# Routing the zone feed-forward in two passes: 24 of 32 batch rows listed before the slots begin, the rest listed while they run, with idle products at the edges of the stages

## The chip, the cores and the metric

The kernel runs on one core of one Trainium2 chip. The metric is the device time of one execution in microseconds (us), as a median over runs. One core has five engines that each work through their own list of instructions in order and wait for each other on semaphores: TensorE (PE, with its weight loads shown as PEld), VectorE (DVE), ScalarE (ACT), GpSimd (POOL) and SyncE (SP), which issues most of the DMAs.

## What is computed

Two transformer layers on x of shape 32 x 64 x 128 (32 batch rows of 64 tokens, so 2048 tokens). Layer 0 is a linear attention, a cross attention to a context, and a feed-forward of 8 zones; layer 1 is a causal linear attention, an ensemble layer and a routed expert layer. The change touches the zone feed-forward of layer 0, which the reference writes like this:

```python
pooled = x.mean(axis=1)
h = jnp.tanh(pooled @ W1 + b1)
logits = h @ W2 + b2
probs = jax.nn.softmax(logits, axis=-1)
top_p, top_i = jax.lax.top_k(probs, TOP_K)
top_w = top_p / top_p.sum(axis=-1, keepdims=True)
...
for e in range(N_ZONES):
    z = jax.nn.gelu(x @ Wa[e]) @ Wb[e]
    zone_outputs = zone_outputs + z * w[:, e, None, None]
return x + zone_outputs
```

x here is the layer-normalised output of the cross attention. Each batch row goes as a whole to its 3 best zones, so a batch row's choice needs the mean over all its 64 tokens, and 32 x 3 = 96 pairs of batch row and zone have to be computed.

## The kernel before

The program is a row of stages. Between two stages every engine drains and raises an end semaphore, and every engine waits for all four of them (`ends`). Tokens lie in X as 16 tiles of 128 tokens, so a tile holds two batch rows. The stages that matter here are the cross attention (`tensor_cross`, `vector_cross`, `scalar_cross`, `pool_cross`), the zones (`tensor_zones`, `vector_zones`, `scalar_zones`, `pool_zones`, `pool_zone_slots`), and the layer stage that follows with the causal attention and the ensembles (`tensor_layer`).

The cross attention runs in 21 ticks, m = 0 to 20. In a tick each engine does one step for several tiles in flight: query for tile m-1, scores for m-2, the mix for m-3, the output for m-4, and the turn of the normed tile for the zones for m-5. That last step also writes `pooled`, the sum over the tokens of each batch row (`zone_lower`). So the last ticks (17 to 20) have only the end of the pipeline left.

The zones stage first routes (`tensor_zone_routes`, `vector_zone_routes`): router products on PE, Tanh on ACT, the three best zones, the place of each batch row in its zone and the lists on DVE in a chain of small operations, and last 12 small products on PE that write the lists. One slot holds two halves of 64 tokens that go to the same zone; there are ZSLOTS = 52 slots. Then the slots run as a pipeline over ticks: POOL picks the two halves of a slot from the normed tokens (`zone_pick`), PE widens (`zone_widen`, three products of 512 columns), ACT applies the Gelu, PE turns, ACT moves, PE narrows (`zone_narrow`), ACT weighs with the share (`zone_weigh`), PE turns back (`zone_y_turn`), and DVE adds both halves into YT (`zone_add_up`, two additions, the second after the first). In the same loop DVE makes gates for the ensembles (`gate_make`, two operations, in two of three ticks). After the slots PE turns YT back in 16 transposes and DVE adds them to X in four operations.

Before, the order of PE in one tick of the slots is: widen slot n, turn slot n-1, narrow slot n-2, turn back slot n-3.

The layer stage begins on PE with waits for weights, for constants made by DVE (`r_at["made"]`) and by POOL, and then six ticks of the causal attention alone (k = 0 to 5). In each of these ticks `keep_busy` issues twice two products of the identity with itself, whose result nobody reads.

## Time and profile before

| what | value |
|---|---|
| median of 3 runs | 728.74 us (726.47 to 729.27) |
| the profiled execution | 724.64 us |
| its span, first to last instruction | 723.3 us |
| mean granted TensorE clock | 0.958 of full speed |
| PE busy | 626.2 us, 87% of the span |
| DVE / ACT / POOL busy | 450.8 / 340.0 / 285.3 us |

The engines' busy shares are averages over stages with different limits. The chain of waits follows the work that ended last back from the end, so what stands in it in a stretch is what that stretch waited for. A timeline row gives start and duration in us, then engine, source line, operation, output and inputs, and in brackets how long the engine had been idle and whose result ended the idle time. The granted clock is 1.00 at 2.4 GHz and 0.50 at 1.2 GHz. An engine name with a q (PEldq, DVEq, POOLq) is that engine's sequencer, which reads instructions and registers ahead of the engine itself.

### The profile page before, as it was taken

How to read it: one execution, taken by the hardware profiler on the slowest of the kernel's cores; microseconds unless marked ns; L12 is line 12 of the kernel's file. 1: busy time of each engine (PE TensorE's matmuls, PEld its weight loads, DVE VectorE, ACT ScalarE, POOL GpSimd, SP SyncE). 2: the span in 40 equal slices, each digit the busy share in tenths (PEclk: the TensorE clock that was granted, in tenths of full speed). 3: DMA queues.
4: the chain of work that ended last, by engine and by line, in shares of the span. 5: the costliest groups of instructions: out<-in, count | busy, mean ns of one | idle time of the engine just before them, and what ended most of it. 6: DMA issues, size and time to landing. Idle time of an engine off the chain costs nothing.

```text
span 723.3 us, 20275 instructions
## 1 busy us (share of the span) xinstructions
PE 626.2 (87%) x6543; PEld 493.3 (68%) x6543; DVE 450.8 (62%) x1687; ACT 340.0 (47%) x814; POOL 285.3 (39%) x512
## 2 busy tenths in 40 slices
PE   5996999998469999996789999899977899999980
PEld 3665877777259999985568878687855566666660
DVE  5987899999324444433655667655756566665665
ACT  3644666656236666653445544352332244444440
POOL 3414655564422222213522122430715555555551
PEclk9999999999869999996999999999999899999995
DMA  8491000000099999917930000000112233333325
GB/s 208 89 326 34 22 22 18 18 19 16 1 176 135 162 160 140 154 24 204 372 126 1 2 1 3 16 16 1 48 38 62 64 80 86 81 83 85 80 73 182
DMA packets 86166, 61.96 MB, mean 86 GB/s; under 512 B 21056, under 2 KB 75968, under 8 KB 85936
## 3 DMA queue, kind: packets, MB, share of 16 engines
q1 hardware_dynamic: 81584, 54.01, 37.9%
q0 software_dynamic: 2528, 5.20, 2.0%
q10 hardware_dynamic: 1952, 1.45, 0.7%
q8 instruction: 57, 0.93, 0.6%
q14 instruction: 45, 0.37, 0.2%
HBM read 37.42 MB, written 23.22 MB: 84 GB/s over the span
## 4 chain that ended last, share of the span: by engine, by line
PE 51%; DVE 17%; issue 17%; POOL 8%; ACT 3%; DMA 3%; DVEq 1%; POOLq 0%; ACTq 0%; SPq 0%
PE banks L954 6%; PE banks L1846 5%; PE banks L1864 5%; PE banks L1847 5%; PE banks L946 3%; PE banks L1856 3%; POOL routed_rows L1768 3%; DVE top L756 2%; DVE pr L758 2%; PE banks L1313 2%; DVE tot L768 2%; POOL rstd L314 2%; DVE h L321 2%; PE banks L937 2%; PE banks L939 2%
## 5 line engine op out<-in xcount | busy, mean ns | idle before, releaser
L314 POOL TENSOR_TENSOR rstd<-ve,neghalf 128x1 f32<-128x1 f32 x80 | 44.9, 562 | 172.0 <-DVE ve L308 172.0
L1993 POOL DMA_INDIRECT answers<-yn,answer_at x47 | 49.2, 1047 | 65.9 <-DVE yn L1957 64.4
L1864 PEld LDWEIGHTS banks<-narrow_mem,ghid 128*128 128x128 f32 x376 | 50.3, 196 | 30.9 <-issue 30.8
L1106 DVE TENSOR_TENSOR YT<-YT,banks 128x64 f32 x104 | 23.0, 221 | 70.2 <-PE banks L962 62.7
L1313 PE MATMUL banks<-wpo,ghid 128*128 128x128 f32 x512 | 64.8, 280 | 0.0
L1931 DVE TENSOR_TENSOR ghid<-ghid,banks 128x512 f32<-128x512 f32 x47 | 32.3, 687 | 50.8 <-PE banks L1847 50.8
L1140 POOL CAST zx<-HT 128x128 fp32r x104 | 28.4, 297 | 86.5 <-PE banks L939 78.1
L1690 ACT ACTIVATE ghid<-banks 128x512 f32<-128x512 f32 x64 | 38.3, 598 | 50.8 <-PE banks L1302 47.6
L1313 PEld LDWEIGHTS banks<-wpo,ghid 128*128 128x128 f32 x512 | 60.5, 193 | 2.0 <-issue 0.5
L1864 PE MATMUL banks<-narrow_mem,ghid 128*128 x376 | 51.4, 281 | 8.5 <-DVE yn L1949 7.7
L321 DVE TENSOR_SCALAR h<-X,mv,rstd 128x128 f32<-128x128 f32 x80 | 41.7, 533 | 24.4 <-POOL rstd L314 23.5
L954 PE MATMUL banks<-narrow_mem,zhidT 128*128 x416 | 54.9, 275 | 0.0
L1014 ACT ACTIVATE zhidT<-banks 128x512 f32<-128x512 f32 x52 | 31.1, 597 | 41.9 <-PE banks L946 41.9
L1455 DVE SCALAR_TENSOR_TENSOR X<-banks,gate,X 128x128 f32<-128x128 f32 x128 | 35.9, 343 | 23.5 <-PE banks L1313 23.5
L954 PEld LDWEIGHTS banks<-narrow_mem,zhidT 128*128 128x128 f32 x416 | 50.5, 192 | 0.0
L1846 PE MATMUL banks<-w,hT 128*128 x94 | 49.7, 612 | 0.2 <-DVE stat L1464 0.2
L1847 PE MATMUL banks<-w,hT 128*128 x94 | 48.6, 599 | 0.0
L1892 ACT ACTIVATE hT<-banks 128x128 f32<-128x128 f32 x47 | 13.0, 277 | 72.5 <-PE banks L1839 72.5
L328 PE MATMUL banks<-consts,h 128*128 128x128 f32 x80 | 23.3, 315 | 27.0 <-DVE h L321 22.0
L826 ACT ACTIVATE pr<-pr 128x512 f32<-128x512 f32 x32 | 20.2, 630 | 40.5 <-DVE pr L758 40.2
L718 PE MATMUL banks<-wvo,ov 64*64 64x128 f32 x1024 | 33.2, 273 | 6.2 <-ACT ov L841 5.1
L673 PE MATMUL banks<-hT,wqk 128*128 128x128 f32 x256 | 32.5, 280 | 6.1 <-ACT hT L333 6.0
(279 smaller groups left out, 1620.3 us busy)
## 6 DMA issues: line engine op xcount, KB each, us to landing
routed_rows<-pad_row SPq DMA_DIRECT2D x1, 16576.5 KB, 116.1
w<-in_L_ffn_W SPq DMA_DIRECT2D x2, 4096.0 KB, 27.0
gb<-in_gamma_beta SPq DMA_DIRECT2D x47, 128.0 KB, 3.2
xg<-routed_rows SPq DMA_DIRECT2D x47, 64.5 KB
narrow_mem<-in_L_ffn_Wa SPq DMA_DIRECT2D x1, 2048.0 KB, 12.1
wpi<-in_proj_inT SPq DMA_DIRECT2D x1, 1024.0 KB, 18.3
ctxT<-in_ctxT SPq DMA_DIRECT2D x32, 32.0 KB, 2.2
ctxd<-in_ctx SPq DMA_DIRECT2D x32, 32.0 KB, 2.2
```

The costliest lines, as they stand in the source:

```text
L314: POOL.tensor_tensor(z.rstd[n % 2][:], z.ve[n % 2][:], neghalf[:, 0:1], ALU.pow).then_inc(z.root, 1)
L321: DVE.tensor_scalar(z.h_of(n), X[:, n, :], z.mv[n % 2][:, 0:1], z.rstd[n % 2][:, 0:1], ALU.subtract, ALU.mult).then_inc(z.normed, 1)
L673: m = PE.matmul(bank[k][:, j * P:(j + 1) * P], wqk[:, 4 * k + j, :], hT[n % 2][:], start=True, stop=True)
L718: m = PE.matmul(out_sums[(b + g) % 2][b * S:(b + 1) * S, :], ov[n % 2][half, g, j, :], wvo[half, g, j, :], start=(j == 0), stop=(j == JX - 1))
L954: m = PE.matmul(bank[4 + n % 2][:, 0:D], zhidT[n % 2][:, c, :], narrow_mem[:, bass.ds(zone + (E0 * F0 + c * D), D)], start=(c == 0), stop= ...
L1313: m = PE.matmul(narrows_of(n)[:, j * P:(j + 1) * P], ghid[e % 2][:, c, j * P:(j + 1) * P], wpo[:, e, c, :], start=(c == 0), stop=(c == CX ...
L1455: DVE.scalar_tensor_tensor(out=X[:, t, :], in0=narrows_of(n)[:, j * P:(j + 1) * P], scalar=gate[:, t, e:e + 1], in1=X[:, t, :], op0=ALU.mu ...
L1690: ACTE.activation(ghid[n % 2][:, c, :], ups[:, c, :], ACT.Relu).then_inc(e_raised, 1)
L1846: PE.matmul(bank[2 * u][:], hT[u][:], w13[:, 0, bass.ds(e, F1)], start=True, stop=True).then_inc(gate_up, 1)
L1847: PE.matmul(bank[2 * u + 1][:], hT[u][:], w13[:, 1, bass.ds(e, F1)], start=True, stop=True).then_inc(value_up, 1)
L1864: m = PE.matmul(bank[5][:, 0:D], prodT[n % 2][:, c, :], narrow_mem[:, bass.ds(e + c * D, D)], start=(c == 0), stop=(c == C1 - 1))
L1993: POOL.indirect_dma_start(a["answers"], bass.IndirectOffsetOnAxis(ap=answer_at[n % ANSWERS][:, 0:1], axis=0), yn[n % ANSWERS][:], None).th ...
```

## The change

1. **Routing in two passes.** Pass 0 routes batch rows 0 to 23 (EARLY = 24, tiles 0 to 11) and fills slots 0 to 31 (ZEARLY = 32). Its steps stand in the last ticks of the cross attention: `zone_hidden(0)` on PE in tick 17, `zone_tanh` on ACT in 17, `zone_logits(0)` on PE in 18, `zone_choose(0)` on DVE in 18, `zone_rank(0)` on PE and `zone_place(0)`, `zone_spread(0)` on DVE in 19, `zone_place_lists(0)` on PE and `zone_list(0)` on DVE in 20. POOL then picks slots 0 and 1 before the cross attention ends. Pass 1 routes all 32 batch rows again, leaves out the halves that pass 0 has placed, and fills slots 32 to 51. Its steps stand in the ticks of the slots: PE after ticks 3, 6, 9 and 14, ACT after 4 and 9, DVE in 7, 10, 11 and 15. Its softmax uses Tanh in place of Exp.
2. **The turned-back result has another place.** `zone_y_turn` writes columns 128 to 255 of the bank that `zone_narrow` writes, in place of banks 6 and 7. Therefore `zone_narrow(n)` waits for the additions of slot n-2 (`z_added`), and `zone_y_turn` no longer does.
3. **Idle products.** `keep_busy` takes a place and a count. There are 6, 2, 4 and 6 products in ticks 0 to 2 of the cross attention, 4, 6 and 8 in ticks 18 and 19, 4 at the start of the zones, 6 ahead of and 12 behind the turning of YT, 12 at the start of the layer stage, and 2 more in each of the six ticks.
4. POOL clears YT ahead of `pad_row`, and makes the causal tables after picking slot 3. Buffers `wqk`, `wvo` and `box` lie further back, so that the routing's buffers do not overlap them.

```diff
+EARLY = 24
+ZEARLY = (K0 * EARLY - E0) // 2
...
+        def keep_busy(place, count=2):
+            for _ in range(count):
+                PE.matmul(place, ident, ident, start=True, stop=True)
...
         def tensor_cross():
             ends(PE, 1)
             for m in range(T + ZTURN):
+                if m < SCORE + 1:
+                    keep_busy(out_sums[0], (6, 0, 4)[m])
                 run(cross_score, m - SCORE)
                 run(cross_out, m - OUT)
+                if m == T + 2:
+                    zone_logits(0)
+                if m == T + 3:
+                    zone_rank(0)
                 run(cross_norm_turn, m - QUERY)
+                if m in (QUERY, SCORE):
+                    keep_busy(out_sums[0], 4 * m - 2)
                 run(zone_norm_turn, m - ZTURN)
                 run(cross_turn, m - MIX)
+                if m == T + MIX - 1:
+                    PE.wait_ge(shifted, 4 * T)
+                    keep_busy(idle_part, 4)
                 run(cross_query, m - QUERY)
                 run(cross_mix, m - MIX)
+                if m >= T + MIX - 1:
+                    keep_busy(idle_part, (6, 8, 0)[m - T - MIX + 1])
+                if m == T + 1:
+                    zone_hidden(0)
+                if m == T + ZTURN - 1:
+                    zone_place_lists(0)
...
         def vector_cross():
...
+                if m == T + 2:
+                    zone_choose(0)
+                if m == T + 3:
+                    zone_place(0)
+                    zone_spread(0)
+                if m == T + ZTURN - 1:
+                    zone_list(0)
...
         def pool_cross():
...
+            POOL.wait_ge(z_step.sem, z_at["listed", 0])
+            for n in range(2):
+                rows_at = zone_numbers(POOL, mybir.EngineType.Pool, zslot_row, 2 * n, 2, (B - 1) * S)
+                zone_pick(n, rows_at)
...
         def zone_narrow(n, zone):
             PE.wait_ge(z_moved, n + 1)
             if n > 1:
-                PE.wait_ge(z_weighed, n - 1)
+                PE.wait_ge(z_added, 2 * n - 2)
...
         def zone_y_turn(n):
             PE.wait_ge(z_weighed, n + 1)
-            if n > 1:
-                PE.wait_ge(z_added, 2 * n - 2)
-            PE.transpose(bank[6 + n % 2][:, 0:P], zy[n % 2][:], ident).then_inc(z_y_turned, 1)
+            PE.transpose(bank[4 + n % 2][:, D:D + P], zy[n % 2][:], ident).then_inc(z_y_turned, 1)
...
         def tensor_zones():
             ends(PE, 2)
-            tensor_zone_routes()
-            PE.wait_ge(z_step.sem, z_at["listed"])
+            keep_busy(idle_part, 4)
+            PE.wait_ge(z_step.sem, z_at["shares listed", 0])
...
                 run(zone_y_turn, n - 3, ZSLOTS)
+                if n == 3:
+                    zone_hidden(1)
+                if n == 6:
+                    zone_logits(1)
+                if n == 9:
+                    zone_rank(1)
+                if n == 14:
+                    zone_place_lists(1)
+            keep_busy(bank[6][:, 0:P], 6)
             for g in range(GROUPS):
...
+            keep_busy(bank[6][:, 0:P], 12)
             PE.drain().then_inc(pe_end, 1)
...
         def vector_zones():
...
                     zone_add_up(n - 3, rows_at)
+                if n == 7:
+                    zone_choose(1)
+                if n == 10:
+                    zone_place(1)
+                if n == 11:
+                    zone_spread(1)
+                if n == 15:
+                    zone_list(1)
                 if n % 3 != 2 and gates:
...
         def tensor_layer():
...
+            keep_busy(narrows_of(0)[:, 0:P], 12)
             for k in range(ENS_FROM):
                 run(causal_score, k - 1)
                 run(causal_spread_root, k - 2)
+                keep_busy(narrows_of(0)[:, 0:P])
                 run(causal_mix, k - 1)
```

On PE at the edge from the cross attention to the zones (ticks 18 to 20 and what follows) the order before is this; L718 is the output, L328 the turn of a normed tile, L966 to L979 the routing, L926 the read of a slot's zone.

```order
L707 MATMUL banks<-prT,ctxd 64x512 x3
L718 MATMUL banks<-wvo,ov 64x128 [waits streamedx,mix_moved]
L718 MATMUL banks<-wvo,ov 64x128 x31
L328 MATMUL banks<-consts,h_0 128x128 [waits store_norm_normed,nz_pooled,store_norm_moved,nz_lowered,q_moved]
L328 MATMUL banks<-consts,h_1 128x128 [waits store_norm_normed,nz_pooled,store_norm_moved,nz_lowered,q_moved]
L966 MATMUL banks<-pooled,rw 32x32 [waits pool_end,act_end,router_loaded,dve_end,pe_end]
L968 MATMUL banks<-rw,rh 32x8 [waits zone_tanh]
L970 MATMUL banks<-both,ones 32x8 [waits zone_step]
L971 MATMUL banks<-both,consts 32x8
L974 MATMUL banks<-in_half,row_start 1x104 [waits zone_step]
```

With the change the same place reads so (L289 is an idle product, L729 the output, L1029 to L1043 are pass 0):

```order
L729 MATMUL banks<-wvo,ov 64x128 x31
L1029 MATMUL banks<-both,ones 32x8 [waits zone_step]
L1030 MATMUL banks<-both,consts 32x8
L336 MATMUL banks<-consts,h_0 128x128 [waits store_norm_normed,nz_pooled,store_norm_moved,nz_lowered,q_moved]
L289 MATMUL banks<-consts 128x128 x8
L336 MATMUL banks<-consts,h_1 128x128 [waits store_norm_normed,nz_pooled,store_norm_moved,nz_lowered,q_moved]
L1036 MATMUL banks<-in_half,row_start 1x64 [waits zone_step]
L1036 MATMUL banks<-in_half,row_start 1x64 x2
L1039 MATMUL banks<-in_half,zone_start 1x32 x3
L1043 MATMUL banks<-in_half,share 64x32 x6
L289 MATMUL banks<-consts 128x128 [waits act_end,pool_end,dve_end,pe_end]
```

The lists of pass 0 now stand ahead of the wait for the stage's end, and only idle products and the read of the zone stand behind it.

On PE inside one tick of the slots, the narrow and the turn back before (L954 narrow, L962 turn back, L926 read of the next zone, L937 widen):

```order
L954 ISA [waits z_weighed,z_moved]
L954 MATMUL banks<-narrow_mem,zhidT 128x128
L954 ISA
L954 MATMUL banks<-narrow_mem,zhidT 128x128
L954 ISA
L954 MATMUL banks<-narrow_mem,zhidT 128x128
L954 ISA
L954 MATMUL banks<-narrow_mem,zhidT 128x128
L962 MATMUL banks<-consts,zy 128x128 [waits z_added,z_weighed]
L926 TENSOR_LOAD zslot_zone
L937 ISA [waits z_gated,z_picked]
```

and with the change (L1001 narrow, L1007 turn back, L973 read of the next zone, L984 widen):

```order
L1001 ISA [waits z_added,z_moved]
L1001 MATMUL banks<-narrow_mem,zhidT 128x128
L1001 ISA
L1001 MATMUL banks<-narrow_mem,zhidT 128x128
L1001 ISA
L1001 MATMUL banks<-narrow_mem,zhidT 128x128
L1001 ISA
L1001 MATMUL banks<-narrow_mem,zhidT 128x128
L1007 MATMUL banks<-consts,zy 128x128 [waits z_weighed]
L973 TENSOR_LOAD zslot_zone
L984 ISA [waits z_gated,z_picked]
```

The wait for the additions has moved from the turn back to the narrow ahead of it.

On DVE in tick 7 of the slots, with the change; before, the two gate operations follow the additions directly:

```order
L1145 TENSOR_TENSOR zl<-banks,rb 32x8 [waits zone_router]
L1147 MAX best<-zl 32x8 [waits zone_step]
L1149 MAX_INDEX best_at<-best,zl 32x8 [waits zone_step]
L1150 COPY one<-best 32x1
L1152 CAST best_atf<-best_at 32x8 [waits zone_step]
L1154 TENSOR_TENSOR hots<-consts,best_atf 32x24 [waits zone_step]
L1157 TENSOR_REDUCE both<-hots 32x8 [waits zone_step]
L1159 TENSOR_SCALAR best<-best,one 32x3
L1161 TENSOR_SCALAR zone_start<-best_atf 32x8
L1245 SCALAR_TENSOR_TENSOR picked<-chosen,weight 128x256 [waits gate_step]
L1248 TENSOR_REDUCE gate<-picked 128x4 [waits gate_step]
L973 TENSOR_LOAD zslot_row
```

The steps of `zone_choose(1)` stand between the additions of one slot and the read of the places for the next.

## Rows read from the trace of the kernel before

**Rows 1.** The page: granted TensorE clock over 40 slices of 18.1 us.
```profile
PEclk9999999999869999996999999999999899999995
```
**Rows 2.** Windows: stretch, length, busy us (count) of PE, PEld, DVE, ACT, POOL; clock, DMA, GB/s.
```profile
195.88:208.20 12.32, 3.71 (x32) 2.73 (x33) 6.07 (x33) 1.76 (x3) 4.26 (x13) 0.50 0.87 149
208.20:212.10 3.90, 3.90 (x11) 3.08 (x12) 0.00 (x0) 0.68 (x2) 1.56 (x6) 0.50 1.22 169
...
324.70:329.05 4.35, 3.58 (x16) 3.18 (x16) 2.75 (x4) 0.00 (x0) 0.00 (x0) 0.61 0.00 0
...
332.50:341.95 9.45, 8.01 (x69) 6.71 (x70) 1.34 (x5) 3.09 (x13) 3.39 (x7) 0.50 1.06 293
```
**Rows 3.** Chain of waits at the edge to the zones: start, us, what.
```profile
193.99 0.36 DVE h L321
...
206.03 1.32 POOLq L926
...
208.20 0.79 PE banks L937
```
**Rows 4.** Timeline, cross attention's end, routing and first picks.
```profile
186.65 1.09 PE L707 MATMUL banks<-prT,ctxd 64*64 64x512 f32 x8 [0.74 <-ACT prT L833]
...
200.04 0.15 DVE L1069 TENSOR_SCALAR size_i<-banks 32x8 int32<-32x8 f32 x1 [0.24 <-PE banks L971]
...
201.84 0.50 DVE L1089 TENSOR_TENSOR in_half<-halves,half_at 32x336 f32<-32x336 f32 x1
...
202.71 1.20 PE L974 MATMUL banks<-in_half,row_start 32*1 32x104 f32 x6 [2.71 <-DVE share L1091]
...
204.36 1.14 PE L979 MATMUL banks<-in_half,share 32*64 32x52 f32 x12
...
208.77 0.52 POOL L1140 CAST zx<-HT 128x128 fp32r x2 [0.71 <-issue]
```
**Rows 5.** Timeline of one slot in the steady part.
```profile
251.06 0.27 PE L962 MATMUL banks<-consts,zy 128*128 128x128 f32 x1
...
251.47 0.57 DVE L1106 TENSOR_TENSOR YT<-YT,banks 128x64 f32 x2 [0.78 <-PE banks L962]
...
251.96 0.42 DVE L1112 SCALAR_TENSOR_TENSOR picked<-chosen,weight 128x256 f32<-128x256 int32 x1
...
252.32 1.06 PE L954 MATMUL banks<-narrow_mem,zhidT 128*128 x8
...
253.21 0.19 PEld L937 LDWEIGHTS banks<-wza_high,zx 128*128 128x128 f32 x1
```
**Rows 6.** Single lines, sequencer instructions: ns min/median/max, first and last start.
```profile
L926 DVEq TENSOR_LOAD <-zslot_row x52: 524/535/1242, 207.3 to 323.3; - x52
...
L954 PEldq FUSED_REGOPS  x4: 46/46/46, 251.6 to 252.0; - x4
...
L937 PEldq FUSED_REGOPS  x1: 42/42/42, 252.8 to 252.8; - x1
```
**Rows 7.** Timeline, start of the layer stage (PE L328 turns, L1353 idle products).
```profile
330.42 0.10 DVE L1592 COPY next_row<-consts 128x16 f32<-128x16 f32 x1
...
332.50 0.45 PE L328 MATMUL banks<-consts,h 128*128 128x128 f32 x1 [4.21 <-DVE h L321]
...
339.12 0.47 PE L328 MATMUL banks<-consts,h 128*128 128x128 f32 x1
...
345.08 0.33 PE L328 MATMUL banks<-consts,h 128*128 128x128 f32 x1
...
345.73 0.53 PEld L1353 LDWEIGHTS banks<-consts 128*128 128x128 f32 x4
...
346.17 0.30 PEld L1221 LDWEIGHTS banks<-hT,wqk 128*128 128x128 f32 x2
```
**Rows 8.** Timeline, start of the cross attention on PE.
```profile
56.35 0.30 PE L328 MATMUL banks<-consts,h 128*128 128x128 f32 x1 [1.83 <-DVE h L321]
...
59.76 1.16 PE L686 MATMUL banks<-ctxT,qx 64*64 64x64 f32 x64 [0.69 <-ACT qx L848]
```

More of the change, by code:

```diff
@@ new lines, in zone_rank, with zone_place_lists @@
+        def zone_rank(p):
+            rows, _, _, there = zone_pass(p)
+            PE.wait_ge(z_step.sem, z_at["counted", p])
+            PE.matmul(there[0:B, 48:48 + E0], ones0[0:rows, :], both0[0:rows, :], start=True, stop=True)
+            PE.matmul(there[0:B, 48 + E0:48 + 2 * E0], before[0:rows, 0:B], both0[0:rows, :], start=True, stop=True).then_inc(z_ranked, 1)
+        def zone_place_lists(p):
+            rows, _, slots, there = zone_pass(p)
+            PE.wait_ge(z_step.sem, z_at["placed", p])
@@ L1048, in vector_zone_routes, with zone_choose @@
                                           in1=ids[0:B, :].unsqueeze(1).to_broadcast([B, 7, E1]), op0=ALU.mult, op1=ALU.add))
-            DVE.wait_ge(r_ld.sem, r_ld.n)
-            DVE.wait_ge(z_router, 2)
-            z.on(DVE.tensor_tensor(zl[:], bank[7][0:B, 0:E0], rb2[:], ALU.add))
+        def zone_choose(p):
+            z = z_step
+            rows, _, _, there = zone_pass(p)
+            b = slice(0, rows)
+            if p == 0:
+                DVE.wait_ge(r_ld.sem, r_ld.n)
+            DVE.wait_ge(z_router, 2 * p + 2)
+            z.on(DVE.tensor_tensor(zl[b], there[b, 32:32 + E0], rb2[b], ALU.add))
@@ L1082, in vector_zone_routes, with zone_spread @@
+            z.on(DVE.tensor_tensor(end0[:], end0[:], ranks0, ALU.add))
+            DVE.wait_ge(z.sem, z.n)
+            z.on(DVE.scalar_tensor_tensor(out=end0[:], in0=off0[:], scalar=float(4 * ZHALVES), in1=end0[:], op0=ALU.mult, op1=ALU.add))
+        def zone_spread(p):
+            z = z_step
+            rows, _, slots, _ = zone_pass(p)
+            b = slice(0, rows)
             DVE.wait_ge(z.sem, z.n)
-            z.on(DVE.tensor_reduce(half_at[:], hots0[:], AX.X, ALU.add))
-            DVE.wait_ge(z_raised, 1)
```

184 lines of the change are left out of this document (119 added, 65 removed).

## The prediction

> **What bounds the kernel now.** I read the page's clock row first, then windows around the zones, then the chain of waits at the edges of the stages, then the timeline where a row of the chain had to be split, and last single sequencer instructions.
>
> The clock row is 9 nearly everywhere; it is lower in slices 11 and 12, in slice 19, and at two later places that the change does not touch [rows 1]. The windows say where: from 195.88 to 212.1 us the granted clock is 0.50, at the end of the turning of YT it averages 0.61, and from 332.50 to 341.95 it is 0.50 again [rows 2]. The two places are the edges of the zones stage, which the change works on.
>
> At the first edge the chain goes from the last normed tile (DVE, from 193.99) through the routing to POOL's first read of a slot's places (206.03) and to the first widening at 208.20 [rows 3]. In these 12.32 us from 195.88 PE is busy 3.71 [rows 2]. This is the gap that pass 0 is to close. Behind it PE is the limit: a slot takes as long as from the turn back at 251.06 to just before the next one, which stands right ahead of the widen's weight load at 253.21, so 2.15 us [rows 5], and PE is never idle in it. What is added to PE inside the slots is paid in full, and what is added to DVE is paid if PE then waits for the additions.
>
> **1. Start of the cross attention: +0.7 us.** A product of the identity costs half of the distance from the two products at 345.73 to the next weight load at 346.17, 0.22 us at 2.4 GHz [rows 7], and I take 0.43 at 1.2 GHz. Six products from the stage's start (PE is idle from 54.5 until 56.35 [rows 8]; I take 55.5 for the barrier inside this wait) last until 56.85 in place of 56.35: +0.5. Four (0.9 us) stand where PE waits 0.69 for the scores: +0.2 [rows 8]. The 2 and 6 others lie in waits for ScalarE. The clock is full there already [rows 1], so nothing is won. Bounds 0 to 1.3.
>
> **2. Start of the zones: -2.1 us.** In tick 18 the mix starts at 186.65 after 0.74 of idle time [rows 4]; of the logits (0.1) and four products (0.9) ahead of it this covers all but 0.35. Six more products (1.3) fall in PE's wait of 1.15 for ScalarE behind the mix, 0.15 too many, and `zone_rank(0)` (0.25) stands ahead of the turn. Together the last normed tile comes 0.75 later, and DVE is done with it at 194.35 + 0.75 = 195.1. Then come `zone_place(0)` and `zone_spread(0)`. In the old routing nine dependent steps go from 200.04 to 201.84, 0.20 each [rows 4]. The new chain has about 13 such steps, then the 0.50 of `in_half` and 0.4 of the shares: 3.4 us, to 198.5. The lists of 52 slots take from 202.71 to 205.50 at 1.2 GHz [rows 4]; for 32 slots I take 2.0, so 200.5, and 0.4 for DVE's copies as before (205.50 to 205.9): 200.9 against 205.9.
>
> But then POOL picks slots 0 and 1 ahead of the barrier. Before, the first read ended 1.3 us behind the table and the second pick ran from 208.77 to 209.29 [rows 3, 4], 3.4 us behind the table. That gives 204.3 for the barrier. Four products at 1.2 GHz end at 206.05, and the first widening starts there, not at 208.20: -2.1. I take the low clock, because PE has little to do from 196 to 204, as in the window of before that is at 0.50 [rows 2]. At the full clock it would be 205.3 and the first slots would fill faster: 1.64 us of widens for two slots at 1.2 GHz become half, and with the first turn 1.4 us are won. Bounds -4.3 to -1.0.
>
> **3. Pass 1 on PE: +1.7 us.** Old lists: 24 matrix passes in 2.79 us at 1.2 GHz [rows 4], half of that with the full clock, less for 20 slots: 1.2. Hidden, logits and ranks are 8 passes at the same price, 0.5. No other work covers it, since PE is the limit. Bounds: 64 small passes of the cross attention take 1.16, 18 ns each [rows 8], so 0.6 below; above, the price at 1.2 GHz, 3.0. The Trainium skill, TensorE: Matmul & The Clock Gate, in its part 1 under "Wait — 56ns, not 53.3ns?", gives about 62 ns per matmul where the sequencer's microcode issues it; as an estimate from that page, 32 passes would be 2.0 us and the sum 0.3 higher. No run here shows yet which holds for these small products.
>
> **4. The wait for the additions ahead of the narrow: +0.5 us.** The turn back starts at 251.06, the two additions run from 251.47 to 252.04, the narrow starts at 252.32 [rows 5]. So the array itself is not held up. Queued behind the wait are the narrow, the turn back, the read of the next zone and the widen. Before, the sequencer passed the narrow's first register step at 251.6 and the widen's at 252.8 [rows 6], while the widen's weights load at 253.21. Now the narrow passes at 252.08, 0.47 later; the turn back has lost one wait (about 0.1), so the widen's step comes at 253.15 to 253.25, and its weights can load at 253.2 to 253.3. A delay d of the widen in every slot makes a slot d/2 longer, as the additions then come earlier against the next narrow. I take d = 0.02, 48 slots: 0.5. Bounds: nothing, and d = 0.12, 2.9.
>
> **5. Pass 1 on DVE: +3.2 us.** In tick 7 the chain of `zone_choose(1)` (7 steps, 1.4 us) stands behind the additions, then the first gate operation (0.42 [rows 5]), and only then the sequencer reads the places of the next slot, 0.535 [rows 6], and 0.2 later the addition starts. Counted from the turn back y of that slot: additions end at y + 0.98, gate operation at 2.9, read at 3.45, additions at 3.65 to 4.2, narrow possible at 4.45. Its turn was at y + 2.15 + 1.26 = 3.4: 1.05 lost. In tick 10 eight steps and a gate give 1.1 in the same way; in tick 11, right behind, `zone_spread(1)` (2.2 us, no gate) gives 1.05. Tick 15 has three short copies and fits. Bounds: 1.5, if the reads overlap more, to 4.5.
>
> **6. End of the zones: +0.3 us.** Six products (1.3 us) run while PE waits for the last additions. The 16 transposes are at the full clock 1.8 instead of 3.58 [rows 2], so DVE's four additions end some 0.9 us earlier. But 12 products stand behind them, 2.65 us, and the barrier waits for PE: 0.1 + 1.85 + 2.65 = 4.6 behind the last addition, 4.35 before. Bounds -0.5 to 1.
>
> **7. Layer stage: -1.6 us.** The constants are made at 330.5, PE's first turn is at 332.50 [rows 7]. Now 14 products, 3.1 us, stand between: 333.6, +1.1. In return the stage starts at 2.4 GHz, if the products hold it. From turn to turn the first tick takes 6.62 us and the second 5.96 [rows 7]. I halve what PE does on the way (project, the two pairs of products, scores, mix; 1.8 us in the first, 0.9 in the part of the second before 341.95): -2.7. The products ahead of the mix in the later ticks lie in the wait for DVE. Bounds -3.0, and +3.1 if the clock is low at the stage's start: the 14 products last 6.0, +4.0 in place of +1.1, and only the 0.9 of the second tick is won.
>
> **The sum:** 0.7 - 2.1 + 1.7 + 0.5 + 3.2 + 0.3 - 1.6 = +2.7 us, so 727.3 for the profiled execution of 724.64. That execution lies 4.1 below the median of 728.74; for the median I add the same 2.7: **731.4 us**.
>
> **Rivals.** (a) *The moved wait lengthens every slot.* It decides from the point where the widen's register step comes later than about 253.15. With d = 0.2 the 48 slots cost 4.8 in place of 0.5: 735.7, slower than before. For it: the sequencer led by only about 0.4 us and the wait comes 0.47 later [rows 5, 6]. Against: one wait less behind it. Chance 0.20. (b) *The products of the layer stage run at 1.2 GHz.* Term 7 becomes +3.1: 736.1. Against: 12 products stand right ahead of the barrier, so PE is idle for only some 1.5 us. Chance 0.08. (c) *Pass 1 hides and the zones start at the full clock.* If DVE's sequencer reads ahead of its waits, term 5 falls to 1.0, and if the 8 and 4 products hold the clock over the edge, term 2 is -4.3: 727.0; with term 7 at -3.0 it is 725.6, and with term 3 at 0.6, 724.5. For it: PE's idle time of 1.83 at the start of the cross attention leaves the clock full [rows 1, 8]. Against: the barrier waits for two picks with PE idle. Chance 0.22. (d) *The change doesn't do what it says*: the lists of pass 0 are ready no earlier than before, since DVE's chain behind the last normed tile is as long as the old one. Then term 2 is about +1 and the time 734.5. Chance 0.05.
>
> **How the numbers follow.** The forecast's case has 0.45, with 728.5 to 734.5 as its own range. A measurement of this kernel can tell about 0.5%, 3.6 us, from no change, so "same" is 725.1 to 732.4. Of the forecast's case 0.32 is same and 0.13 slower; (a) gives 0.18 slower and 0.02 same, (b) 0.08 slower; (c) 0.12 faster and 0.10 same; (d) 0.05 slower. I move 0.05 from slower to faster, because the cost of pass 1 was counted step by step where steps may overlap. Faster 0.17, same 0.44, slower 0.39. The range reaches from the low end of (c) to just above (a) and (b): 724.5 to 738.0.
>
> **What would show it.** Right: first widening about 2 us earlier, at clock 0.50; slot time 2.15 to 2.17 us outside ticks 3 to 15; three gaps of about 1 us on PE ahead of narrows in ticks 9, 12 and 13, released by DVE's additions; layer stage at clock 1.00 with its first turn 4.5 us behind the barrier. Wrong: slots of 2.2 us and more (a), a layer stage at 0.50 (b), or no such gaps and clock 1.00 at the first widening (c).

## The result, and the profile after

The changed kernel takes **730.12 us** (median of 20 runs, 727.39 to 734.24). The kernel before, run 20 times in the same session, takes 725.38 us (721.39 to 729.88), not the 728.74 of its first three runs. The ratio is 1.0065, 95% interval 1.0043 to 1.0086: 4.7 us slower, just over the half per cent that a measurement of this kernel can tell from nothing. The profiled execution has a span of 728.7 us against 723.3.

The clock row of the page after is what the change was after: the low slices of [rows 1] at the zones' edges are gone but for one.

```profile
PEclk9999999999979999999999999999999899999995
```

In windows of the changed kernel (columns as in [rows 2]) the low clock is left from the lists of pass 0 to the first slots; the turning of YT and the layer's first ticks are at 1.00, where [rows 2] have 0.61 and 0.50.

```profile
196.22:204.24 8.02, 2.40 (x26) 1.99 (x26) 3.55 (x20) 0.33 (x2) 1.34 (x5) 0.70 0.00 0
204.24:209.50 5.26, 5.26 (x19) 4.34 (x19) 1.75 (x5) 1.83 (x2) 2.47 (x4) 0.50 0.37 102
...
333.16:335.13 1.97, 1.97 (x20) 1.97 (x19) 1.28 (x3) 0.00 (x0) 0.00 (x0) 1.00 0.01 4
337.85:347.52 9.67, 6.93 (x87) 6.00 (x88) 3.40 (x14) 3.47 (x11) 5.57 (x12) 1.00 0.84 236
```

The start of the zones in the timeline after: POOL's second pick, four idle products (L289) behind the barrier, the first widening (L984), the first narrow (L1001). They answer to 208.77 in [rows 4] and 208.20 in [rows 3].

```profile
203.50 0.52 POOL L1281 CAST zx<-HT 128x128 fp32r x2 [0.25 <-issue]
...
204.24 2.05 PE L289 MATMUL banks<-consts 128*128 128x128 f32 x8 [2.78 <-POOLq L946]
205.94 0.77 PE L984 MATMUL banks<-wza_high,zx 128*128 x1
...
211.37 1.06 PE L1001 MATMUL banks<-narrow_mem,zhidT 128*128 x8
```

One steady slot after, the answer to [rows 5]: turn back (L1007), additions (L1239), narrow (L1001), the next turn back. It comes 2.22 us behind the first; it was 2.15. The narrow's eight passes span 1.13 us, not 1.06.

```profile
250.90 0.27 PE L1007 MATMUL banks<-consts,zy 128*128 128x128 f32 x1
...
251.31 0.57 DVE L1239 TENSOR_TENSOR YT<-YT,banks 128x64 f32 x2 [0.85 <-PE banks L1007]
...
252.15 1.13 PE L1001 MATMUL banks<-narrow_mem,zhidT 128*128 x8
253.12 0.27 PE L1007 MATMUL banks<-consts,zy 128*128 128x128 f32 x1
```

Pass 1 in the timeline: the additions of DVE that the first late narrow waits for, three narrows of PE that start late, in ticks 9, 12 and 13, and the lists (L1036 to L1043), which stand between a turn back and a widen that otherwise starts 0.02 to 0.04 us after it.

```profile
228.06 0.57 DVE L1239 TENSOR_TENSOR YT<-YT,banks 128x64 f32 x2 [0.35 <-issue]
...
228.88 1.15 PE L1001 MATMUL banks<-narrow_mem,zhidT 128*128 x8 [0.68 <-ACT zhidT L1090]
...
237.00 1.15 PE L1001 MATMUL banks<-narrow_mem,zhidT 128*128 x8 [0.95 <-DVE YT L1239]
...
239.88 1.15 PE L1001 MATMUL banks<-narrow_mem,zhidT 128*128 x8 [0.49 <-DVE YT L1239]
...
243.09 0.27 PE L1007 MATMUL banks<-consts,zy 128*128 128x128 f32 x1
243.30 0.37 PE L1036 MATMUL banks<-in_half,row_start 32*1 32x40 f32 x6
243.51 0.30 PE L1039 MATMUL banks<-in_half,zone_start 32*1 32x20 f32 x6
...
244.34 0.50 PE L984 MATMUL banks<-wza_high,zx 128*128 x1
```

The first late narrow is put down to ACT's move, but that had long been done (a wait for several semaphores is named by the last event that the profile has); DVE's additions end at 228.63, just ahead of the narrow.

The end of the zones and the start of the layer: the last slots still come 2.2 us apart, 12 products (two passes each) follow the turning of YT, the barrier lets ACT load its table at 337.85, and 14 products stand ahead of the first turn (L336; [rows 7] have 332.50 and 339.12).

```profile
328.79 0.27 PE L1007 MATMUL banks<-consts,zy 128*128 128x128 f32 x1
...
329.19 0.57 DVE L1239 TENSOR_TENSOR YT<-YT,banks 128x64 f32 x2 [1.64 <-PE banks L1007]
330.01 1.15 PE L1001 MATMUL banks<-narrow_mem,zhidT 128*128 x8 [0.95 <-DVE YT L1239]
331.00 0.27 PE L1007 MATMUL banks<-consts,zy 128*128 128x128 f32 x1
...
334.96 2.84 PE L289 MATMUL banks<-consts 128*128 128x128 f32 x24
337.85 1.28 ACT L1848 ACT_TABLE_LOAD   x1 [6.28 <-PEq L1078]
...
339.38 3.36 PE L289 MATMUL banks<-consts 128*128 128x128 f32 x28 [1.57 <-DVE next_row L1732]
...
342.58 0.27 PE L336 MATMUL banks<-consts,h 128*128 128x128 f32 x1
...
347.52 0.31 PE L336 MATMUL banks<-consts,h 128*128 128x128 f32 x1
```

In the last slots PE has nothing else to do, so the path through the additions shows its own length: from the turn back 0.40 us to the additions, 0.57 in them, 0.25 to the narrow and 0.99 to the next turn back, 2.21 in all.

Laid side by side, landmark by landmark, the two traces differ like this (us; turn backs are counted from slot 0, the barrier is the start of ACT's table load behind it, at 329.13 before; PE's last product of the stage ahead starts at 54.03 and 54.57):

| stretch | before | after | difference | predicted |
|---|---|---|---|---|
| stage ahead of the cross attention (not touched) | | | +0.54 | 0 |
| 1: to the cross attention's first turn | 56.35 | 57.55 | +0.66 behind that | +0.7 |
| 2: to the first widening | 208.20 | 205.94 | -3.46 behind those | -2.1 |
| first widening to turn back 0 | 8.37 | 8.82 | +0.45 | 0 |
| 3, 5: turn backs 0 to 14, beyond 14 slots of 2.217 | | 36.14 - 31.04 | +5.10 | +4.9 |
| 4: the same 14 slots at the new pitch | 30.22 | 31.04 | +0.82 | +0.5 for this row and the next two |
| 4: turn backs 14 to 48 | 72.83 | 75.67 | +2.84 | |
| 4: turn backs 48 to 51 (the last slots drain) | 3.48 | 5.05 | +1.57 | |
| 6: last turn back to the barrier | 6.03 | 6.23 | +0.20 | +0.3 |
| 7: barrier to the layer's fifth turn | 22.51 | 21.47 | -1.04 | -1.6 |
| all behind it (not touched) | 371.66 | 369.38 | -2.28 | 0 |

So terms 1 and 6 and the sum of 3 and 5 came out near their price, term 2 is 1.4 us better, term 7 is 0.6 worse, and the wait for the additions costs 5.2 us, not 0.5.

The sum over the touched places is +7.1 us, the medians differ by 4.7. The last row shows why one trace is no measure of the whole: that untouched part took 367.3 to 371.7 us in twelve traces of ten kernels. The experiments show a second reason, a clock that differs between executions of the kernel before. Set against a second trace of that kernel (below), the same touched places sum to +1.8: row 2 becomes -9.8, the row from the last turn back to the barrier +1.3, the others move by less than 0.4. The 4.7 of the medians lies between the two sums.

### The profile page after: what moved, and what is told of

It is laid out like the page before. It is cut to its first block, busy times and chain, and to the rows that moved or that the text cites. A ratio compares the mean times of both kernels' runs of the same rounds, so it can differ in the third digit from the quotient of the medians.

```text
span 728.7 us, 20653 instructions
## 1 busy us (share of the span) xinstructions
PE 645.3 (89%) x6739; PEld 509.3 (70%) x6739; DVE 456.0 (63%) x1722; ACT 339.7 (47%) x816; POOL 285.3 (39%) x512
## 4 chain that ended last, share of the span: by engine, by line
PE 50%; DVE 19%; issue 17%; POOL 8%; ACT 2%; DMA 2%; DVEq 1%; PEld 0%; PEldq 0%; POOLq 0%; ACTq 0%; SPq 0%
PE banks L1001 7%; PE banks L2004 5%; PE banks L1986 5%; PE banks L1987 5%; PE banks L993 3%; PE banks L1996 3%; POOL routed_rows L1908 3%; DVE top L786 3%; DVE pr L788 2%; DVE tot L798 2%; PE banks L1456 2%; PE banks L289 2%; DVE h L329 2%; PE banks L984 2%; POOL rstd L322 2%
## 5 line engine op out<-in xcount | busy, mean ns | idle before, releaser
L1239 DVE TENSOR_TENSOR YT<-YT,banks 128x64 f32 x104 | 23.0, 221 | 72.7 <-PE banks L1007 63.8
L1001 PE MATMUL banks<-narrow_mem,zhidT 128*128 x416 | 57.9, 282 | 3.4 <-DVE YT L1239 2.6
L1001 PEld LDWEIGHTS banks<-narrow_mem,zhidT 128*128 128x128 f32 x416 | 50.4, 191 | 6.4 <-issue 5.0
L336 PE MATMUL banks<-consts,h 128*128 128x128 f32 x80 | 22.9, 311 | 19.4 <-DVE h L329 14.4
L925 POOL TENSOR_TENSOR pr<-pr,tot 128x512 f32<-128x512 f32 x32 | 32.9, 1047 | 12.4 <-DVE tot L800 12.4
L729 PE MATMUL banks<-wvo,ov 64*64 64x128 f32 x1024 | 32.8, 273 | 4.5 <-ACT ov L880 3.5
```

The lines of the kernel that those rows point to most:

```text
L729: m = PE.matmul(out_sums[(b + g) % 2][b * S:(b + 1) * S, :], ov[n % 2][half, g, j, :], wvo[half, g, j, :], start=(j == 0), stop=(j == JX - 1))
L925: POOL.tensor_tensor(pr[u][:, heads, :], pr[u][:, heads, :], tot[u][:, heads].unsqueeze(2).to_broadcast([P, 8, S]), ALU.mult).then_inc(sha ...
L1001: m = PE.matmul(bank[4 + n % 2][:, 0:D], zhidT[n % 2][:, c, :], narrow_mem[:, bass.ds(zone + (E0 * F0 + c * D), D)], start=(c == 0), stop= ...
```

## The experiments

**Theory L**: the moved wait closes a loop. Turn back, additions, narrow and the next turn back release one another once in every tick, and the loop is as long as PE's own work in a slot, or longer. The rivals were the shared bank or the two passes as such (P), and DVE's steps of pass 1 (D).

### The loop opened: turn back in one bank

```diff
 zone_narrow:
-                PE.wait_ge(z_added, 2 * n - 2)
+                PE.wait_ge(z_weighed, n - 1)
 zone_y_turn:
+            if n > 0:
+                PE.wait_ge(z_added, 2 * n)
-            PE.transpose(bank[4 + n % 2][:, D:D + P], zy[n % 2][:], ident)
+            PE.transpose(bank[6][:, 0:P], zy[n % 2][:], ident)
```

> The changed kernel with one thing altered: the turn back of every slot goes to bank 6 and waits there for the additions of the slot before; the narrow waits for the weighing again, as before the change; pass 1 keeps bank 7. Theory L (a loop): behind pass 1 a slot takes 2.22 us because the turn back, the additions (0.41 later, 0.57 long), the narrow (0.27 later) and the next turn back (0.97 later) release one another in every tick. With the wait at the turn back this loop is open: 2.14 to 2.16 us from turn back to turn back, the last three slots drain in about 3.5 us and not 5.05, and DVE's steps of pass 1 cost PE about 1 us and not 2.65, because a late addition holds up only the turn back one slot later. Together some 7 us off: 722 to 725, where the changed kernel has 730. Rival P: the pitch comes from something else that the two passes brought (PE's sequencer is no faster, or the bank): still 2.22, and 729 to 731. Rival D: the pitch is 2.15 again but DVE's steps still stop PE for 2.65 us: 725 to 726.

Measured: 724.03 us (12 runs, 722.07 to 725.87), ratio to before 0.9972 (0.9955 to 0.9989): 6.1 below the changed kernel's median, and for the first time below the kernel before. The pitch is 2.14 in every slot behind pass 1. In the timeline (turn back L1009, additions L1241, narrow L1001):

```profile
257.04 0.27 PE L1009 MATMUL banks<-consts,zy 128*128 128x128 f32 x1
...
257.44 0.57 DVE L1241 TENSOR_TENSOR YT<-YT,banks 128x64 f32 x2 [1.57 <-PE banks L1009]
...
258.28 1.06 PE L1001 MATMUL banks<-narrow_mem,zhidT 128*128 x8
...
259.18 0.27 PE L1009 MATMUL banks<-consts,zy 128*128 128x128 f32 x1
```

Turn backs 0 to 51 take 110.9 us in place of 116.9. So the two passes as such do not make the pitch, and that part of P falls; the shared bank went out with the same edit, and the next run answers for it. Two parts of the expectation were too good: the drain took 4.11 us, since with one bank each of the last turn backs waits for the additions before it, and turn backs 0 to 14 still took 34.1, 4.1 over the pitch. Some 1.7 of the 4.1 stand in the ticks behind DVE's steps, between the 1 of theory L and the 2.65 of rival D.

### The wait alone, on the kernel before

```diff
 zone_narrow:
-                PE.wait_ge(z_weighed, n - 1)
+                PE.wait_ge(z_added, 2 * n - 2)
 zone_y_turn:
-            if n > 1:
-                PE.wait_ge(z_added, 2 * n - 2)
```

> The kernel before with one thing altered: the narrow waits for the additions of two slots before, and the turn back waits for them no more; banks, routing and products are as before. Theory L: 2.22 us from turn back to turn back in place of 2.145, in some 48 slots (+3.6), and 1.5 more where the last slots drain: 5 us slower than before, ratio 1.007. Rival P (the two passes or the shared bank make the pitch): 2.145 and no difference to before. The prediction's term 4 (0.01 a slot): 0.5 us slower, pitch 2.155.

The trace shows the loop by itself. The pitch is 2.22, in the same banks as before and with routing in one pass, so the rest of P, the shared bank, falls too:

```profile
257.14 0.27 PE L960 MATMUL banks<-consts,zy 128*128 128x128 f32 x1
...
257.55 0.57 DVE L1104 TENSOR_TENSOR YT<-YT,banks 128x64 f32 x2 [1.64 <-PE banks L960]
...
258.39 1.13 PE L954 MATMUL banks<-narrow_mem,zhidT 128*128 x8
...
259.36 0.27 PE L960 MATMUL banks<-consts,zy 128*128 128x128 f32 x1
```

The narrow's line in its sequencer view (columns as in [rows 6]) shows the register steps at 258.3 to 258.7, behind the additions' end at 258.12; the first of the narrow's passes lasts 349 ns in place of 275:

```profile
L954 PE MATMUL banks<-narrow_mem,zhidT x11: 275/275/349, 256.8 to 259.2; 128*128 x11
...
L954 PEldq FUSED_REGOPS  x4: 46/46/46, 258.3 to 258.7; - x4
```

In [rows 6] they came at 251.6 to 252.0, ahead of the narrow at 252.32. From turn back 0 to 51 this trace has 111.76 us, before 106.53: **+5.23**, the same as the three rows of term 4 in the table together (0.82 + 2.84 + 1.57). Theory L gave 5.1. The median, 734.42 (ratio 1.0127, 1.0100 to 1.0153), is 8.8 above that of before, more than expected. Its profiled execution took 728.84; the four others 733.25 to 736.68. Those have no trace, but every run's mean granted clock is known: 0.958 in the first, 0.946 to 0.949 in the four. Runs of the kernel before take 724.14 (median of 9) at 0.957 to 0.959 and 728.64 (median of 5) at 0.948 and 0.949. So at a like clock the moved wait costs 4.7 in the first run and 4.6 in the one at 0.949, and most of the distance between the five runs goes with the clock. Why four of them had the lower one is not shown.

### Without the new products, and the kernel before once more

> The changed kernel without any of its new idle products; routing and waits as changed. Read by place. Start of the cross attention: first query about 0.65 us earlier against the stage's start, if the products only delay. Start of the zones: the four products stand ahead of the first widening for 2.05 us; if the clock comes back a fixed time behind PE's first work, the first widening comes 2 us earlier and the first narrow about 1 us earlier; if the products themselves bring the clock back, the first narrow is no earlier. End of the zones: the 16 turnings at 0.50 again (3.6 us in place of 1.97), the barrier 0.2 to 0.3 earlier against the last addition. Layer: first turn 1.3 us earlier against the barrier, but at clock 0.50, and 6.6 and 6.0 us to the next turns in place of 4.9 and 5.4: 1.0 us later at the fourth turn. In all within 1 us of the changed kernel, 729 to 731.

```diff
-            keep_busy(...)
```

Nine calls are taken out, and nothing is put in their place. Measured: 733.85 us (4 runs, 729.48 to 737.09), ratio 1.0104 (1.0061 to 1.0146), 3.7 above the changed kernel's median and outside the 729 to 731 expected, though with four runs the interval still holds the changed kernel's 1.0065. The miss is in the first place named. In windows from turn to turn the cross attention's first two tiles took 7.19 and 7.99 us at 0.50 and 0.60; with products they take 4.61 and 6.26:

```profile
57.82:65.01 7.19, 6.14 (x81) 5.43 (x82) 1.27 (x7) 1.77 (x4) 2.61 (x5) 0.50 0.10 22
65.01:73.00 7.99, 5.34 (x85) 4.69 (x81) 5.17 (x12) 2.92 (x6) 3.66 (x5) 0.60 0.08 18
```

PE was idle for 1.82 us ahead of the first turn here, for 1.83 in the kernel before [rows 8], which had the full clock [rows 1]. So that kernel was run again for its trace:

> The kernel before, one more execution with its trace. If the clock at the cross attention's start is a matter of the execution, the first two tiles may take 7.2 and 8.0 us from turn to turn at 0.50 in place of 4.5 and 6.26; if the shown execution is the rule, 4.5 and 6.26.

Its time was 726.64 us, and the same two windows are

```profile
57.30:63.73 6.43, 5.38 (x82) 4.77 (x82) 1.27 (x7) 1.77 (x4) 2.60 (x5) 0.61 0.12 26
63.73:72.54 8.81, 6.16 (x85) 5.46 (x82) 5.18 (x12) 2.92 (x6) 3.66 (x5) 0.50 0.07 17
```

4.5 us more than the 4.50 and 6.26 of the first trace, in the same kernel behind the same idle time. The clock there is a matter of the execution. The run with the wait alone, which has no products there either, kept the full clock (5.00 and 6.25; the 0.5 more is a wait for a DMA). So of four traces without products there two lost the clock. Eight traces of the changed kernel and of experiments that have products there show 4.5 to 4.6 for the first tile and the full clock. In how many executions the kernel before loses it is not shown. The mean granted clock of its runs only gives the trend: it is 0.958 and 0.950 in the two traces and 0.944 to 0.964 in 62 runs, half of them at 0.953 or below, and the lower it is, the longer the run (correlation -0.83).

Elsewhere the run without products agrees. At the zones' start its first narrow came 7.04 us behind POOL's second pick, with the four products 7.87: they delay by 0.8 and bring nothing there. The turning of YT ran at 1.00 without any products ahead of it, as it also did in the second trace of the kernel before and with the wait alone; the 0.61 of [rows 2] is the exception among four traces. The layer's ticks ran at 0.53: from the first turning of YT to the layer's fifth turn 26.84 us, with products 26.16.

### The products alone, on the kernel before

The same calls in the cross attention's start, the zones' end and the layer's start; routing, waits and banks as before.

> The kernel before (routing in one pass, its waits and banks) with the new idle products of the cross attention's start (6, 2, 4, 6), of the zones' end (6 and 12) and of the layer's start (12, and 2 more in each tick). Terms 1, 6 and 7 of the prediction alone: +0.7, +0.3, -1.6, so 0.6 us faster than before if the clock of the kernel before is full at the start of the cross attention in its usual execution. Theory V: it is not always (in the run without the products it was 0.50 there and cost some 4 us); then the products also take away executions, the spread of the times is narrower than before's, and the median is 1 to 3 us below it.

Measured: 724.87 us (10 runs, 722.32 to 726.80) beside 725.98 of before; ratio 0.9983 (0.9958 to 1.0009). The times spread over 4.5 us in 10 runs, over 8.8 in the 29 of before; as fewer runs spread less of themselves, the standard deviations are the fairer measure, 1.6 and 2.1. That is the direction of theory V, but neither this nor the difference of the medians is clear of noise: not settled by this run.

### Pass 1's steps moved apart

This edit stands on the run with one bank, not on the changed kernel.

```diff
-                if n == 11:
+                if n == 14:
                     zone_spread(1)
-                if n == 15:
+                if n == 18:
                     zone_list(1)
-                if n % 3 != 2 and gates:
+                if n % 3 != 2 and n not in (7, 10) and gates:
...
+        def y_bank(n):
+            return bank[6 + n % 2] if n > YONE else bank[6]
```

`YONE` is 20; `zone_place_lists(1)` moves from tick 14 to 17.

> The run with the turn back in one bank, and besides: pass 1's spread is three ticks later (14 in place of 11), its lists in tick 17 and their copies in tick 18; ticks 7 and 10 make no gate; from slot 21 on the turn back alternates between banks 6 and 7 again. Theory L: DVE's steps stop PE only when two long ticks follow one another (in the run with one bank 0.74 and 0.56 us behind the spread, 0.2 behind the place, 0.3 behind the choice) or by the drain (4.1 us in place of 3.5). So only PE's own work of pass 1 is left, some 2.1 us in the first 18 slots, and the drain is 3.5: 2 us below the run with one bank, 721.5 to 722.5. Rival: those stalls are not DVE's but the sequencer's behind pass 1's own instructions; then no more than the drain's 0.6 is won, 723.4.

Measured: 722.23 us (10 runs), ratio 0.9965 (0.9938 to 0.9991), in the range expected; the trace tells the theories apart better than this time does. The drain is 3.49 us, and turn backs 0 to 51 take 109.2, 1.7 less than with one bank alone. There the stalls for DVE were 0.24 behind the choice, 0.21 behind the place and 1.29 behind the spread; here nothing is left behind the choice, 0.27 behind the place and 0.47 behind the spread. The rest that pass 1 costs over the pitch is PE's own: 0.38, 0.35 and 0.41 for the hidden step, the logits and the ranks, 1.24 for the lists. So theory L holds but for these 0.7 us, and the rival, that the stalls belong to the sequencer behind pass 1's own instructions, falls.

### Products trimmed and filled in

This edit too stands on the run with one bank.

```diff
-                    keep_busy(out_sums[0], (6, 0, 4)[m])
+                    keep_busy(out_sums[0], (3, 0, 2)[m])
...
-                    keep_busy(idle_part, (6, 8, 0)[m - T - MIX + 1])
+                    keep_busy(idle_part, (6, 13, 11)[m - T - MIX + 1])
                     zone_place_lists(0)
+                    keep_busy(idle_part, 10)
...
-            keep_busy(idle_part, 4)
...
-            keep_busy(bank[6][:, 0:P], 12)
+            keep_busy(bank[6][:, 0:P], 5)
...
-            keep_busy(narrows_of(0)[:, 0:P], 12)
+            keep_busy(narrows_of(0)[:, 0:P], 6)
```

> The run with the turn back in one bank, and besides other numbers of idle products: 3 and 2 ahead of the first turn and scores of the cross attention in place of 6 and 4; in the cross attention's last ticks 13 and 11 in place of 8 and none, and 10 behind the lists of pass 0; none ahead of the first widening in place of 4; 5 behind the turning of YT in place of 12; 6 at the layer's start in place of 12. Theory W: the products are paid where they run past what PE waits for, and the clock is kept by any of them that leave no long gap. By place: cross attention's first query 0.5 us earlier; lists of pass 0 in 1.2 us in place of 2.05, and the widenings at clock 1.00, the first narrow 5.0 to 5.5 us behind POOL's second pick in place of 7.5 to 7.9; end of the last of DVE's four additions to the barrier 0.1 in place of 1.5; layer's first turn 3.3 us behind the barrier in place of 4.7, at clock 1.00. In all 6 us below the run with one bank: 717 to 719. Rival C: with fewer products the clock is low again in the layer's start, which costs 2 to 3 us there, and 720 to 722 in all.

Measured: 719.00 us (10 runs, 716.07 to 721.71), ratio 0.9911 (0.9884 to 0.9938): 5.0 below the run with one bank, where 6 were expected; the time is the upper end of the range given. In its timeline PE is now busy up to the lists and behind them, the lists run at the full clock, and the layer's first turn needs 8 products, not 14:

```profile
196.63 2.62 PE L289 MATMUL banks<-consts 128*128 128x128 f32 x22
199.63 0.49 PE L1039 MATMUL banks<-in_half,row_start 24*1 24x64 f32 x6 [0.38 <-DVE share L1222]
...
200.83 2.50 PE L289 MATMUL banks<-consts 128*128 128x128 f32 x20
...
327.91 1.28 ACT L1850 ACT_TABLE_LOAD   x1 [5.39 <-DVEq L1277]
329.45 2.02 PE L289 MATMUL banks<-consts 128*128 128x128 f32 x16 [1.74 <-DVE next_row L1734]
331.31 0.27 PE L336 MATMUL banks<-consts,h 128*128 128x128 f32 x1
```

The cross attention's first turn comes 0.75 us behind the first product, with 6 products 1.41. The lists take 1.2 us up to the next products, where they took 2.1; the first narrow (208.57) stands 5.63 behind POOL's second pick, not 7.87; the layer's first turn 3.40 behind the barrier, not 4.73, and the turns then follow as in the changed kernel (4.94 and 5.39). Rival C falls.

### Both together, and the rival of one pass

> The two runs before this one together: turn back in one bank up to slot 20, spread of pass 1 three ticks later, and the products trimmed and filled. They lie in different places, so the gains add up: 715.5 to 717.5, ratio to the kernel before 0.987 to 0.990. Rival: the parts meet in DVE or in the clock, and less than 1 us is won over the better of the two.

Measured: 716.88 us (6 runs), ratio 0.9890 (0.9852 to 0.9929), and in a second measurement, beside the next run, 716.56 (6 runs), ratio 0.9878 (0.9841 to 0.9914). The gains add up: 1.8 and 5.0 us below the run with one bank apart, 7.2 together. This is the fastest version of the study.

> The combined run once more, beside the run with one pass: 715.5 to 718.

Would one pass do as well, if its edges are cared for in the same way? Besides the products shown and the trimmed ones, this run has one edit more: DVE copies into `pad_row` behind the routing and not ahead of it, so that the routing no longer waits for POOL's filling of YT.

```diff
+            keep_busy(bank[2][:, 0:P], 6)
             PE.wait_ge(z_step.sem, z_at["counted"])
...
+            keep_busy(bank[2][:, 0:P], 11)
             PE.wait_ge(z_step.sem, z_at["placed"])
...
             tensor_zone_routes()
+            keep_busy(bank[2][:, 0:P], 8)
...
             z = z_step
             first3 = slice(0, K0)
-            DVE.wait_ge(filled.sem, filled.n)
-            DVE.tensor_copy(pad_row[:, D:], idle_place).then_inc(pad_made, 1)
...
             DVE.wait_ge(filled.sem, filled.n)
+            DVE.tensor_copy(pad_row[:, D:], idle_place).then_inc(pad_made, 1)
```

> The kernel before, routed in one pass with its own waits and banks, with the trimmed products (3 and 2 at the cross attention's start, 6 and 5 at the zones' end, 6 at the layer's start) and others in the routing's gaps (6 ahead of the ranks, 11 ahead of the lists, 8 behind them); the copy into the pad row comes behind the routing, so the routing no longer waits for POOL's filling of YT (1.3 us in the trace of before). Theory T (two passes pay): the first turn back comes no earlier than 17 us behind the last normed tile, 4 us later than in the combined run, which pays 4 us for pass 1 in return, so the two are level to within 1 us: 716 to 719. Rival S: the routing at the full clock is so short that one pass wins by more than 1 us: below 715.8. Rival U: two passes stay ahead by more than 2 us: above 719.

Measured: 718.89 us (11 runs, 717.36 to 723.88), ratio 0.9909 (0.9878 to 0.9939), 2.3 above the combined run beside it; the intervals of the ratios overlap, but five of the six times of the combined run lie below all eleven of this one. By the traces the first turn back stands 20.9 us behind the start of the last normed tile, in the combined run 16.0, which then pays 3.3 more up to turn back 51: 1.6 for the two passes. That lies between what T and U gave. One pass with its edges filled wins 8.0 us over the kernel before, the combined run beside it 10.3: most of the gain is had at the edges, and some 2 us are the two passes'. Some 1.3 of the 8.0 are not the clock's: from the logits to DVE's first step on them the routing takes 0.38 us here and 1.70 before, because of the moved copy.

## Why the prediction held, and where it failed

The time lies in the range and 1.3 us under the number forecast. Much of that is luck: the forecast was +2.7 on a median of 728.74 that 20 runs put at 725.38, and the change itself cost 4.7. Term 4 was 4.7 too low; the high median (3.4) and term 2, 1.4 better than its price, hid that in the total. What came was not the forecast's own case but the slots of 2.2 us that the prediction named as the sign of rival (a).

**The failing step is term 4**, "I take d = 0.02, 48 slots: 0.5": the wait cost 5.2. "So the array itself is not held up" holds for the narrow's start alone, which stands some 1.25 us behind the turn back both before (251.06 to 252.32 in [rows 5]) and after (250.90 to 252.15). The text compared the narrow's first register step with the narrow's start and went on to the widen; but the narrow's own register steps now come behind the additions, its first pass lasts longer (349 ns in place of 275 with the wait alone), and everything behind that pass, the next turn back included, comes 0.07 later in every slot. The loop could not be added up from [rows 5]: 0.41 to the additions, 0.57 in them, 0.28 to the narrow and 0.89 to the next turn back make 2.15, but four stretches from one turn back to the next always make the slot time, whatever waits in them. What the loop takes shows where PE waits in it, in the last slots: 2.21 us, more than the 2.14 of PE's work in a slot, so there was no slack. Rival (a) had the right place, and its 4.8 was near the 5.2, but not by its mechanism (d/2 with d = 0.2 at the widen): the 48 slots cost 3.66, and it left out the drain, where PE has time to spare and the loop still sets 2.2 us a slot: 1.57 of the 5.23 us.

The Trainium skill, PSUM — Partial Sum Buffer, under "PSUM bank collisions raise a hardware error", says that a TensorE write and a VectorE read of one bank and the same partitions at one time are an error even at disjoint columns. The changed kernel puts the turn back beside the narrow's result in one bank, so by that rule its narrow has to wait for the additions; the run with one bank for the turn back alone needs no such wait. No run here shows the rule: none tried the shared bank without the wait.

**Terms 3 and 5** (1.7 and 3.2) came to 5.1. PE's own share is 2.07: 0.30 for the hidden step, 0.27 for the logits, 0.34 for the ranks, 1.16 for the lists, over the pitch of 2.217. That is 65 ns for each of the 32 passes on average, but two passes cost about as much as four: as an estimate from these four numbers, a step costs 0.2 us and each of its passes 41 ns. The 0.2 shows in the lists, whose first pass starts 0.21 us behind the turn back (243.09 to 243.30), where a widen would start after 0.02 to 0.04. The Trainium skill, TensorE: Matmul & The Clock Gate, has about 62 ns per matmul in the section the prediction named. The trace does not agree: the first six passes of the lists start 35 ns apart (243.30 to 243.51), and the 18 ns a pass of [rows 8] are lower still. DVE's stalls are 0.86, 1.12 and 0.67 where 1.05, 1.1 and 1.05 were forecast, in the ticks named (by the prediction's own steps, 0.98 + 1.4 + 0.42, the gate operation of tick 7 ends at 2.8 and not at 2.9). So term 3 was 0.4 too low and term 5 some 0.5 too high. One more tick, of 2.59 us, makes up the rest and has no step of pass 1 in it: the second addition of slot 2 starts 0.72 us behind the first (219.90 and 220.62), not 0.35, and the narrow waits for it. That is the same loop again; why the addition was late stays open.

**Term 2** (-2.1) was -3.5. The chain from the last normed tile to the lists (3.4), the lists (2.1, forecast 2.0), the copies and the four products came as forecast; the clock fell to 0.50 during the lists. POOL's two picks took 2.3 us from the tables to the barrier, not 3.4: the second read, on which the price of 208.77 in [rows 4] rested, cost 0.25 us of idle time and not 0.71. The last normed tile was late by 0.42 and not 0.75.

**Term 1** was right as a delay (+0.66). "Nothing is won" was wrong: it rested on the clock row of one execution, and the next one of the same kernel had 0.61 and 0.50 there.

**Term 6** (+0.3) was +0.20 against the first trace of the kernel before. In its second trace and with the wait alone the 16 turnings ran at 1.00 without products, and the barrier stood 4.89 and 4.82 behind the last turn back, not 6.03; against those the products of the changed kernel (6.23) cost 1.3 and won nothing in the turning; what they hold for the layer's start stands in term 7. Like term 1 it rested on the clock of one execution. **Term 7** (-1.6) was -1.04: the first turn 1.36 later, the four ticks behind it 2.40 shorter at clock 1.00. Rival (b) did not come, nor (c): pass 1 does not hide, and the clock was low at the first widening. Rival (d) fell with the first widening.

What stays open: how often executions of the kernel before lose the clock, and so how the 4.7 of the medians comes from the 7.1 and the 1.8 that its two traces give; what makes the untouched stages differ by up to 4.3 us; and why four runs with the wait alone had a lower clock.

## What to carry to other kernels

Before a wait is moved, follow the loop that it closes. Its links have to be taken from places where they bind, since the stretches from one instance of an instruction to the next always add up to the pitch. The last slots of a pipeline, where the busy engine has time to spare, show a loop's own length; here it was 2.21 us against 2.14 of work, and it binds most there. A wait also holds back the register steps behind it in the sequencer's queue. Before idle products are put at a place, read more than one trace of it: where the clock holds without them, they only cost time. Where they are needed, they belong into waits and are counted so that they end when the wait does: here 12 cut to 5 or 6 kept the clock and gave back time.

## What was not expected of the hardware

Behind the same idle time of PE (1.83 us) one execution of the same kernel went on at clock 1.00 and another at 0.50 to 0.61, for 15 us: 4.5 us of difference that the shown profile of one execution hides. The 16 turnings of YT, at 0.61 in that trace, ran at 1.00 in the second trace of the same kernel and in the run without any added products.
